# Attention pipeline one slot longer: transposes three and values four slots behind the scores

## The chip, the cores and the metric
The kernel runs on one core of one Trainium2 chip. The metric is the device time of one execution in microseconds.

## The reference
Two decoder layers over 64 sequences of 64 tokens with 128 features, in float32. Each sublayer ends in `x = layernorm(x + f(x))`:

```python
x = _layernorm(x + _L0_attn_ref(x, ...))          # causal attention with a position bias, 16 heads
x = _layernorm(x + _L0_xattn_ref(x, ctx, ctx, ...))  # gated matrix recurrence over the context, 8 heads
x = _layernorm(x + _L0_ffn_ref(x, ...))           # quantised input, ternary weights
x = _layernorm(x + _L1_attn_ref(x, ...))          # causal attention applied three times, same keys and values
x = _layernorm(x + _L1_xattn_ref(x, ctx, ctx, ...))  # cross attention
x = _layernorm(x + _L1_ffn_ref(x, ...))           # 8 experts, the best 2 per token
```

The three attentions compute `softmax(q k^T * scale + mask) v` per head, then a projection with `Wo` and a bias.

## The kernel before
The 4096 tokens are cut into 8 chunks of 4 steps; a step is 128 tokens, two sequences. Everything is written out by hand: each engine (TensorE, ScalarE, VectorE, GpSimd, SyncE) has its own instruction list, and semaphores tie them together.

All three attentions run through one software pipeline. `steps_of` (line 140) lists the steps (stage, chunk, round, t). Stage 0 is the first attention: steps 0 to 31 in order of chunks, which are segment 0. Stages 1 (three rounds) and 2 are mixed with each other in steps 32 to 159, segment 1, in four units of chunks. Between the segments lie the recurrent stage and the ternary layer, and behind segment 1 the blocks of the experts.

A slot n is what each engine does for one turn of its loop (`attention` in each engine's block):

- TensorE: `score(n)` (mask at line 762, scores at 775) into the four psS banks; `turn(n - LAG_T)`, eight transposes into psT (line 785); `mix(n - LAG_M)`, probabilities times values and row sums into psV (lines 800 and 806); then the items of the slot.
- ScalarE: `copied(n)` brings the scores to sS (line 1046); `exps(n - LAG_T)` (line 1051) writes PT; then its share of the items.
- VectorE: `peak(n)`, the row maximum (line 1286); `context(n - LAG_M)`, the reciprocal of the row sums and a product into q (lines 1292, 1293); its share of the items; and the normalisation (line 1182, or 1277 for gx) for an x or gx of the next slot.
- GpSimd: `shift(n)`, two subtractions of the maximum in place (line 586); the power of an out item of the slot before (line 578); the residual of an x item (line 572); sends of tokens to the experts' regions.

psT, psV and psX are single buffers. sS has four, PT three, the maxima three. `score(n)` waits until `copied(n-1)` is done, `turn(n)` until `exps(n-1)` and `shift(n)` are, `mix(n)` until `exps(n)` and `context(n-1)` are (semaphores copied, prob, shifted, ctx_done).

Items are the work of a whole chunk between the slots, placed by hand in `items_of` (line 171) as (phase, chunk number). Numbers 0 to 7 are stage 0, 8 to 15 stage 1, 16 to 23 stage 2. "x" transposes the normalised input (line 678), "ctx" the context, "k" and "q" (line 739) and "v" (line 687) are the projections, "out" (line 747) is the output projection, which VectorE adds to the residual (line 1197) and takes moments of; "gx", "gl" and "gr" (lines 696, 702, 708) are the experts' gate. Each item's matmuls go into psX, and an item waits until the one before has been taken from it (semaphore mix_free). An out item also waits for the context of its chunk's last step:

```python
pe.wait_ge(A["ctx_done"], LAST[gc] + 1)
```

In segment 0 the items of chunk c lie in slots 4c to 4c+3, out of the chunk before in slot 4c+3 (line 186). `SLOTS` says where each segment's loop ends: with `LAG_M` slots behind the last step in segment 0, at a fixed slot in segment 1.

Of the kernel before, what the change touches and what calls it, by code (L numbers as in the profile page):

```python
# [30 lines left out]
NCH = 8  # L31
# [41 lines left out]
def spread(ap, shape):  # L73
    return ap.broadcast_to(shape)
# [57 lines left out]
N_MID = NT  # L132
N_END = NT + 3 * NT + NT
N_LAST = N_END + 20
LAG_T, LAG_M = 2, 3
UNIT = 2 * TPC
UNITS = NCH // 2

# [32 lines left out]
def items_of():  # L171

    at = {n: [] for n in range(N_LAST)}
    start = {0: [("x", 0), ("ctx", 0), ("k", 0), ("v", 0), ("q", 0)], N_MID: [("x", 8), ("k", 8), ("v", 8), ("q", 8)]}

    def put(n, *what):
        at[n].extend(what)

    for c in range(NCH):
        n = TPC * c  # L180
        if c + 1 < NCH:
            put(n, ("x", c + 1))
            put(n + 1, ("k", c + 1), ("ctx", c + 1))
            put(n + 2, ("v", c + 1), ("q", c + 1))
        if c:
            put(n + 3, ("out", c - 1))
    put(N_MID + 2, ("out", NCH - 1))

    def unit(n, plan):
        for p, ph, g in plan:  # L190
            put(n + p, (ph, g))

    a, x = NCH, 2 * NCH
    n = N_MID
    unit(n, [(0, "x", a + 1), (0, "k", a + 1), (1, "v", a + 1), (2, "q", a + 1), (5, "bias", x),
             (6, "x", a + 2), (7, "k", a + 2), (8, "v", a + 2), (9, "q", a + 2),
             (12, "x", a + 3), (13, "k", a + 3), (14, "v", a + 3), (15, "q", a + 3), (23, "out", a)])
    n += 24
    for u in range(1, UNITS):
        new, c, old = a + 2 * u + 2, x + 2 * u - 2, x + 2 * u - 3  # L200
        unit(n, [(0, "k", c), (2, "v", c), (3, "x", c), (4, "out", a + 2 * u - 1), (5, "q", c), (7, "k", c + 1), (8, "x", c + 1)])
        if u > 1:
            unit(n, [(1, "gl", old), (6, "gr", old)])
        if u < UNITS - 1:
            unit(n, [(10, "v", c + 1), (12, "q", c + 1), (13, "x", new), (14, "k", new), (16, "out", c), (18, "gx", c), (19, "v", new),
                     (20, "gl", c), (21, "q", new), (22, "gr", c), (23, "x", new + 1), (25, "k", new + 1), (27, "out", c + 1),
                     (28, "v", new + 1), (29, "q", new + 1), (30, "gx", c + 1), (31, "out", a + 2 * u)])
        else:
            d, e = c + 2, c + 3
            unit(n, [(10, "v", c + 1), (12, "q", c + 1), (16, "out", c), (18, "gx", c), (20, "gl", c), (22, "gr", c),  # L210
                     (25, "k", d), (27, "out", a + 2 * u), (28, "v", d), (29, "k", e), (30, "x", d), (31, "q", d),
                     (32, "out", a + 2 * u + 1), (33, "v", e), (34, "x", e), (35, "q", e), (36, "out", c + 1), (38, "gx", c + 1),
                     (39, "gl", c + 1), (40, "out", d), (41, "gr", c + 1), (42, "gx", d), (43, "gl", d), (44, "out", e), (45, "gr", d),
                     (46, "gx", e), (47, "gl", e), (48, "gr", e)])
        n += 32
    return start, at


FIRST_ITEMS, ITEMS = items_of()


# [41 lines left out]
def decoder(nc, x_in, ctx_in, c32, c16, attn_w, ml_w, ffn_w, ffn_t, ffn_s, moe_c, moe_g, moe_w12, moe_w3, xg, yg, out):  # L263
# [3 lines left out]
    with ExitStack() as stack:  # L267
        def sb(name, shape, dt=F32):
            return stack.enter_context(nc.sbuf_tensor(name, shape, dt))

        def sem(name):
            return stack.enter_context(nc.semaphore(name))
# [22 lines left out]
        q = sb("q", [P, HELD, CW])  # L295
# [74 lines left out]
        def by_expert(a):  # L370
            return ofkeys(a, TPC * NEXP).rearrange("p (t g) -> p t g", t=TPC)

        gl, ge, gx = (by_expert(32 * k) for k in range(3))
# [20 lines left out]
        def ctx_of(c):  # L394
# [26 lines left out]
        M = {k: sem(f"m_{k}") for k in (  # L421
            "x_norm", "x_kept", "mix_full", "mix_free", "k_spread0", "k_spread1", "gate_abs", "gate_exp", "gate_ln", "gate_lf",
            "score", "decay", "prod", "turned", "turned_out", "ctx_full", "ctx_done", "nm", "enm", "ones",
            "pool", "summed", "stat", "rstd", "dve", "var")}
# [712 lines left out]
        def _(dve):  # L1137
# [4 lines left out]
            def normalise(c, u, s, prev):  # L1142

                dve.wait_ge(prev, c + 1)
                if not (isinstance(c, int) and c < 2):
                    dve.wait_ge(s["x_kept"], c - 1)
                for t in range(TPC):
                    n = c * TPC + t
                    ins = dve.tensor_scalar(xs[:, u, t * P:(t + 1) * P], xres[:, n, :], mv[:, n, 0:1],
                                            rstd[:, bass.ts(n, 1)], ALU.subtract, ALU.mult)  # L1150
                ins.then_inc(s["x_norm"], 1)
# [171 lines left out]
            def ml_prepare(c, u, ph):  # L1323
                n = c * NP_ + MP.index(ph) if ph in MP else None
                if ph == "norm":
                    normalise(c, u, M, A["rstd"])
                if ph == "lf":
                    dve.wait_ge(M["gate_ln"], c + 1)
                    dve.scalar_tensor_tensor(lf, pre[:, :, 8:16], 0.0, flog, ALU.min, ALU.subtract).then_inc(M["gate_lf"], 1)
                if ph in ("norm", "lf", "x"):  # L1330
                    return
                dve.wait_ge(M["mix_full"], n + 1)
                if ph == "v":
                    src = psX[:, :].rearrange("p (t b j d) -> p t b j d", t=TPC, b=2, j=4)
                    for h2 in range(2):
                        rows = slice(h2 * SEQ, (h2 + 1) * SEQ)
                        for b in range(2):
                            o = h2 * 32 + b * 16
                            ins = dve.tensor_copy(vm[rows, u, :, :, o:o + 16], src[rows, :, b, :, :])
                    ins.then_inc(M["mix_free"], 1)  # L1340
                elif ph == "pre":
                    dve.tensor_tensor(pre, psX[:, 0:64].rearrange("p (t g) -> p t g", t=TPC),
                                      spread(mlw[:, 48:64].unsqueeze(1), [P, TPC, 16]), ALU.add).then_inc(M["mix_free"], 1)
                    dve.wait_ge(M["mix_free"], n + 1)

                    dve.scalar_tensor_tensor(fabs, pre[:, :, 8:16], -1.0, pre[:, :, 8:16], ALU.mult, ALU.min).then_inc(M["gate_abs"], 1)
                elif ph == "cum":
                    chain.link(dve.tensor_copy(cum, psX[:, 0:32]))
                    dve.tensor_tensor(agate.rearrange("p (t g) -> p t g", t=TPC), pre[:, :, 0:8],
                                      cum.rearrange("p (t g) -> p t g", t=TPC), ALU.subtract).then_inc(M["mix_free"], 1)  # L1350
                elif ph == "a":
                    chain.link(dve.tensor_copy(aT, psX[0:32, 0:P]))

                    chain.link(dve.tensor_tensor_scan(MT, cst[0:32, C_RST:C_RST + P], aT, 0.0, ALU.add, ALU.max))
                    a4 = aT.rearrange("p (b k) -> p b k", b=2).unsqueeze(2)
                    d4 = cst[0:32, C_DEL:C_DEL + 8].unsqueeze(1).unsqueeze(3)
                    dve.tensor_tensor(abd[0:32, u, :, :, :], spread(a4, [32, 2, 8, SEQ]), spread(d4, [32, 2, 8, SEQ]),
                                      ALU.mult).then_inc(M["mix_free"], 1)
                else:
                    dve.tensor_scalar(negM[u], psX[:, 0:32].rearrange("p (t g) -> p t g", t=TPC), -1.0, None,  # L1360
                                      ALU.mult).then_inc(M["mix_free"], 1)
                    dve.wait_ge(M["mix_free"], n + 1)
                    dve.tensor_tensor(enm[u], negM[u], cum.rearrange("p (t g) -> p t g", t=TPC), ALU.subtract)\
                       .then_inc(M["nm"], 1)
# [312 lines left out]
```

## Time and profile before

| | us |
|---|---|
| median of 3 runs | 1267.77 |
| lowest, highest | 1267.41, 1276.27 |
| the profiled execution | 1273.04 |
| its span | 1270.7 |

The span is the time from the first to the last instruction of the core; the execution's own time is some 2 us longer. Rows of the timeline give start and duration in us; matmuls are pipelined, so the recorded end of one lies a little behind the start of the next. Segment 0 runs from about 21 to 198 us, segment 1 from about 487 to 1030. A number in square brackets behind a row is the idle time of the engine ahead of it, and what ended it.

### The profile page before, as it was taken

The numbers are of one execution on the slowest core, as the hardware profiler recorded it, in microseconds if no ns is written. First come the engines' busy times: TensorE is split into PE (matmuls) and PEld (weight loads), VectorE is DVE, ScalarE is ACT, GpSimd is POOL, SyncE is SP. The second block draws the span as 40 slices with busy tenths as digits, with TensorE's granted clock in tenths as the row PEclk, the third lists the DMA queues.
The fourth block names the chain that finished last, engine by engine and source line by source line (L and its number), as shares of the span: only waits on it lengthen the run. The fifth ranks groups of instructions, "written<-read, shape, count | busy, mean of one in ns | idle before, by whom it ended". The sixth has DMA issues, their size and how long they took to land.

```text
span 1270.7 us, 40017 instructions
## 1 busy us (share of the span) xinstructions
PE 1042.6 (82%) x16567; PEld 715.1 (56%) x16567; DVE 821.5 (65%) x2157; ACT 584.0 (46%) x840; POOL 643.4 (51%) x595
## 2 busy tenths in 40 slices
PE   5889888989997347999989998899988733999980
PEld 2556564555554333666666666666665632888870
DVE  2656564566666784877788787887777732555545
ACT  3666642332331005666756565666656300444434
POOL 5555440333335534666657576667767434444443
PEclk9999977788879567999999899999999855999995
DMA  6010001222222000000000000000002001222217
GB/s 190 20 36 19 12 10 68 81 98 101 92 79 93 0 1 1 4 3 3 3 3 18 5 13 9 13 9 10 13 11 76 31 21 49 58 58 58 59 32 198
DMA packets 49240, 52.64 MB, mean 41 GB/s; under 512 B 6564, under 2 KB 36773, under 8 KB 48822
## 3 DMA queue, kind: packets, MB, share of 16 engines
q1 hardware_dynamic: 35240, 24.05, 6.9%
q10 hardware_dynamic: 9504, 17.58, 3.6%
q0 software_dynamic: 4320, 8.47, 2.0%
q8 instruction: 134, 2.20, 0.7%
q14 instruction: 42, 0.34, 0.1%
HBM read 19.85 MB, written 28.58 MB: 38 GB/s over the span
## 4 chain that ended last, share of the span: by engine, by line
PE 53%; DVE 23%; ACT 8%; issue 7%; POOL 7%; DMA 2%; SPq 0%; ACTq 0%; POOLq 0%; DVEq 0%
PE psS L959 7%; PE psT L785 6%; PE psS L775 4%; DVE small L1286 4%; PE psV L800 4%; PE psV L973 4%; POOL sS L586 3%; PE psX L739 3%; ACT sS L1046 3%; PE psV L806 3%; DVE rec L1292 3%; PE psT L885 2%; PE psT L880 2%; PE psS L762 2%; ACT kv L1037 2%
## 5 line engine op out<-in xcount | busy, mean ns | idle before, releaser
L586 POOL TENSOR_TENSOR sS<-sS,small 128x512 f32<-128x512 f32 x320 | 327.1, 1044 | 264.1 <-DVE small L1286 263.3
L1286 DVE TENSOR_REDUCE small<-sS 128x16 f32<-128x1024 f32 x160 | 194.8, 1217 | 144.4 <-ACT sS L1046 142.9
L1046 ACT COPY sS<-psS 128x1024 f32<-128x1024 f32 x160 | 162.3, 1014 | 151.4 <-PE psS L775 151.1
L785 PE MATMUL psT<-cst,sS 128*128 128x128 f32 x1280 | 180.0, 285 | 0.7 <-ACT PT L1051 0.7
L785 PEld LDWEIGHTS psT<-cst,sS 128*128 128x128 f32 x1280 | 141.7, 144 | 62.5 <-issue 54.6
L1051 ACT ACTIVATE PT<-psT 128x1024 f32<-128x1024 f32 x160 | 164.9, 1031 | 9.4 <-PE psT L785 9.3
L1292 DVE RECIPROCAL rec<-psV 128x128 f32<-128x128 f32 x160 | 152.0, 950 | 8.6 <-PE psV L806 8.0
L800 PE MATMUL psV<-PT,kv 128*32 128x64 f32 x5120 | 106.5, 225 | 19.8 <-DVE q L1293 15.3
L665 POOL DMA_INDIRECT yg<-kv x71 | 68.9, 970 | 105.9 <-DVE kv L1525 104.0
L775 PE MATMUL psS<-kv,q 32*64 32x256 f32 x2560 | 113.3, 411 | 2.9 <-ACT q L1040 1.9
L800 PEld LDWEIGHTS psV<-PT,kv 128*32 128x32 f32 x5120 | 81.3, 111 | 48.4 <-issue 36.1
L806 PE MATMUL psV<-PT,cst 128*32 128x128 f32 x2560 | 101.5, 275 | 0.0
L959 PE MATMUL psS<-kv 128*128 x284 | 96.6, 463 | 0.6 <-DVE kv L1512 0.6
L636 POOL TENSOR_TENSOR small<-small,cst 128x32 f32<-128x32 f32 x8 | 43.3, 5417 | 76.2 <-DVE small L1400 76.2
L622 POOL DMA_INDIRECT xg<-early,vm x64 | 64.7, 1011 | 29.2 <-issue 15.7
L1518 DVE TENSOR_TENSOR kv<-kv,psS 128x342 f32<-128x342 f32 x71 | 36.3, 512 | 65.3 <-PE psS L959 65.3
L1126 ACT COPY kv<-psT 114x384 f32<-114x384 f32 x71 | 34.0, 478 | 78.8 <-PE psT L966 78.8
L973 PEld LDWEIGHTS psV<-w,kv 114*128 114x128 f32 x426 | 58.4, 191 | 15.6 <-issue 1.9
L806 PEld LDWEIGHTS psV<-PT,cst 128*32 128x32 f32 x2560 | 66.4, 111 | 0.2
L1094 ACT ACTIVATE sS<-psT 128x512 f32<-128x512 f32 x32 | 19.1, 597 | 102.2 <-PE psT L885 102.2
L739 PE MATMUL psX<-xT,wts 128*128 128x512 f32 x80 | 49.8, 707 | 16.0 <-ACT kv L1034 11.3
L973 PE MATMUL psV<-w,kv 114*128 x426 | 59.2, 275 | 1.4 <-ACT kv L1126 1.4
(199 smaller groups left out, 1736.3 us busy)
## 6 DMA issues: line engine op xcount, KB each, us to landing
xg<-filler ACTq DMA_DIRECT2D x66, 260.0 KB, 2.4
kv<-xg SPq DMA_DIRECT2D x71, 65.0 KB
kv<-in_w_e SPq DMA_DIRECT2D x1, 2736.0 KB, 10.2
xs<-in_x SPq DMA_DIRECT2D x8, 256.0 KB, 3.0
vm<-in_ctx SPq DMA_DIRECT2D x8, 256.0 KB, 3.4
early<-ctxT SPq DMA_DIRECT2D x64, 32.0 KB, 2.0
ctxT<-yg SPq DMA_DIRECT2D x8, 256.0 KB, 4.3
sS<-yg SPq DMA_DIRECT2D x8, 256.0 KB, 5.0
```

The costliest lines, as they stand in the source:

```text
L586: g.tensor_tensor(p, p, spread(rmax[n % 3][:, 8 * h:8 * h + 8].unsqueeze(2), [P, 8, SEQ]), ALU.subtract).then_inc(A["shifted"], 1)
L739: mm = pe.matmul(psX[:, :], wt[:, w:w + P], src, start=True, stop=True)
L775: mm = pe.matmul(psS[b * SEQ:(b + 1) * SEQ, i * CW:i * CW + 256].rearrange("p (a k) -> p a k", a=4), q[rows, w, o:o + SEQ], kbd[w][rows, : ...
L785: mm = pe.transpose(psT[:, j * P:(j + 1) * P], sS[:, n % 4, j * P:(j + 1) * P], ident)
L800: pe.matmul(psV[32 * i:32 * (i + 1), b * SEQ:(b + 1) * SEQ], vbd[gc % HELD][:, 2 * t + b, j, :], PT[:, n % 3, j * P + b * SEQ:j * P + (b + ...
L806: mm = pe.matmul(psV[32 * i:32 * (i + 1), P:2 * P], cst[:, C_ROW + 32 * o:C_ROW + 32 * (o + 1)], PT[:, n % 3, j * P:(j + 1) * P], start=o ...
L959: pe.matmul(pair[b % 2][:, h * CW:h * CW + HID], xTb[b % 2], w12[:, bass.ds(e * (2 * HID) + h * HID, HID)], start=True, stop=True).then_in ...
L973: mm = pe.matmul(psV[:, 0:P], hidT[b % 2][0:HC, p * P:(p + 1) * P], w3[:, bass.ds(e * (3 * P) + p * P, P)], start=p == 0, stop=p == 2)
L1046: act.copy(sS[:, n % 4, :].rearrange("p (i k) -> p i k", i=ROWS), sS_bank[:, :, 0:256]).then_inc(A["copied"], 1)
L1051: act.activation(PT[:, n % 3, :], psT[:, :], ACT.Exp).then_inc(A["prob"], 1)
L1286: dve.tensor_reduce(rmax[n % 3], sS[:, n % 4, :].rearrange("p (h k) -> p h k", h=16), AX.X, ALU.max).then_inc(A["peak"], 1)
L1292: a_chain.link(dve.reciprocal(rec[:, n % 2, :], psV[:, P:2 * P]))
```

## The change
Both lags grow by one: the transposes and the exponential come three slots behind the scores, mix and context four. Segment 0 so has one more slot (36 instead of 35), and out(7) moves to the last of them. In segment 1 most out items, and some x, q items behind them, move one slot later; others stay. The loop that places the items of segment 0 is not edited. VectorE gets a wait for the ones that GpSimd writes into vm ahead of the first values of the recurrent stage.

```diff
-LAG_T, LAG_M = 2, 3
+LAG_T, LAG_M = 3, 4
...
-    put(N_MID + 2, ("out", NCH - 1))
+    put(N_MID + 3, ("out", NCH - 1))
...
-             (12, "x", a + 3), (13, "k", a + 3), (14, "v", a + 3), (15, "q", a + 3), (23, "out", a)])
+             (12, "x", a + 3), (13, "k", a + 3), (14, "v", a + 3), (15, "q", a + 3), (24, "out", a)])
...
-        unit(n, [(0, "k", c), (2, "v", c), (3, "x", c), (4, "out", a + 2 * u - 1), (5, "q", c), (7, "k", c + 1), (8, "x", c + 1)])
+        unit(n, [(0, "k", c), (2, "v", c), (4, "x", c), (5, "out", a + 2 * u - 1), (6, "q", c), (7, "k", c + 1), (8, "x", c + 1)])
...
-                     (20, "gl", c), (21, "q", new), (22, "gr", c), (23, "x", new + 1), (25, "k", new + 1), (27, "out", c + 1),
-                     (28, "v", new + 1), (29, "q", new + 1), (30, "gx", c + 1), (31, "out", a + 2 * u)])
+                     (20, "gl", c), (21, "q", new), (22, "gr", c), (23, "x", new + 1), (25, "k", new + 1), (28, "out", c + 1),
+                     (28, "v", new + 1), (29, "q", new + 1), (30, "gx", c + 1), (32, "out", a + 2 * u)])
...
-                     (25, "k", d), (27, "out", a + 2 * u), (28, "v", d), (29, "k", e), (30, "x", d), (31, "q", d),
+                     (25, "k", d), (28, "out", a + 2 * u), (28, "v", d), (29, "k", e), (30, "x", d), (31, "q", d),
...
                 if ph == "v":
+                    if c == 0:
+                        dve.wait_ge(M["ones"], 3)
                     src = psX[:, :].rearrange("p (t b j d) -> p t b j d", t=TPC, b=2, j=4)
```

## Rows read from the trace of the kernel before
**Rows 1.** The page: busy us, share of the span and instructions of each engine.
```profile
PE 1042.6 (82%) x16567; PEld 715.1 (56%) x16567; DVE 821.5 (65%) x2157; ACT 584.0 (46%) x840; POOL 643.4 (51%) x595
```
**Rows 2.** Table of stretches: length, each engine's busy us, granted clock, DMA share, GB/s.
```profile
38.80:159.60 120.80, 105.88 (x2236) 70.08 (x2232) 75.68 (x151) 75.71 (x109) 63.75 (x64) 1.00 0.08 23
...
690.00:770.00 80.00, 74.08 (x1606) 49.77 (x1596) 62.65 (x126) 51.30 (x66) 55.05 (x55) 0.96 0.04 11
770.00:850.00 80.00, 73.33 (x1651) 51.15 (x1653) 64.82 (x149) 48.51 (x56) 51.92 (x51) 0.98 0.03 10
850.00:930.00 80.00, 71.88 (x1664) 49.20 (x1660) 63.91 (x134) 48.21 (x60) 53.60 (x53) 0.98 0.03 10
```
**Rows 3.** Timeline of slot 15 in segment 0: start, us, engine, line, operation.
```profile
96.07 1.09 PE L785 MATMUL psT<-cst,sS 128*128 128x128 f32 x8
...
97.09 0.65 PE L800 MATMUL psV<-PT,kv 128*32 128x64 f32 x32
...
98.11 1.16 PE L747 MATMUL psX<-wts,q 128*128 128x128 f32 x8
98.43 0.95 DVE L1292 RECIPROCAL rec<-psV 128x128 f32<-128x128 f32 x1
...
99.20 0.41 PE L762 MATMUL psS<-cmask 64*64 64x256 bf16 x8
99.41 0.29 DVE L1293 TENSOR_TENSOR q<-psV,rec 128x128 f32<-128x128 f32 x1
...
99.61 0.68 DVE L1197 TENSOR_TENSOR xres<-psX,xres 128x512 f32<-128x512 f32 x1
```
**Rows 4.** Line 785: its engine sat idle before it (us, times) until.
```profile
  POOL sS L586: 0.4, 1
```
**Rows 5.** Waits of TensorE over the span: us in total, times, longest.
```profile
PE psV L800 <- DVE q L1293: 15.3, 22, 2.0
...
PE psV L800 <- ACT PT L1051: 3.9, 2, 1.9
```
**Rows 6.** Timeline, slot 34, the last of segment 0: out(7).
```profile
196.26 0.29 DVE L1293 TENSOR_TENSOR q<-psV,rec 128x128 f32<-128x128 f32 x1
196.70 1.13 PE L747 MATMUL psX<-wts,q 128*128 128x128 f32 x8 [1.50 <-DVE q L1293]
```
**Rows 7.** Timeline, slot 31: behind out(6).
```profile
175.82 0.29 DVE L1293 TENSOR_TENSOR q<-psV,rec 128x128 f32<-128x128 f32 x1
...
176.77 1.12 PE L678 MATMUL psX<-cst,xs 128*128 128x128 f32 x4 [3.77 <-DVE xres L1197]
```
**Rows 8.** Timeline, slot 156: scores behind a q item.
```profile
985.25 0.69 PE L775 MATMUL psS<-kv,q 32*64 32x256 f32 x16 [0.87 <-ACT q L1040]
```
**Rows 9.** Timeline: gx(16) in slot 74, x(22) in slot 150, x(23) in slot 154.
```profile
648.35 0.63 PE L696 MATMUL psX<-cst,early 128*128 128x128 f32 x4 [1.96 <-DVE early L1277]
...
962.16 0.63 PE L678 MATMUL psX<-cst,xs 128*128 128x128 f32 x4 [0.87 <-DVE xs L1182]
...
979.96 0.63 PE L678 MATMUL psX<-cst,xs 128*128 128x128 f32 x4 [1.71 <-DVE xs L1182]
```
**Rows 10.** Timeline, slots 91 and 92: x(18) and the slot behind it.
```profile
717.85 0.65 PE L800 MATMUL psV<-PT,kv 128*32 128x64 f32 x32 [1.94 <-ACT PT L1051]
...
719.67 1.09 PE L678 MATMUL psX<-cst,xs 128*128 128x128 f32 x4 [0.74 <-DVE xs L1182]
...
722.35 1.97 PE L785 MATMUL psT<-cst,sS 128*128 128x128 f32 x8
```
**Rows 11.** Timeline, slots 161 to 163: the drain of segment 1.
```profile
1009.48 0.56 PE L712 MATMUL psX<-vm,moc 128*128 128x32 f32 x2
...
1010.93 1.08 PE L800 MATMUL psV<-PT,kv 128*32 128x64 f32 x32 [0.88 <-DVE q L1293]
...
1011.75 1.11 PE L806 MATMUL psV<-PT,cst 128*32 128x128 f32 x16
...
1015.25 1.85 PE L702 MATMUL psX<-mog,early 128*128 128x8 f32 x8 [0.77 <-ACT early L1001]
```

## The prediction
> **What bounds the kernel now.** I first read the page's engine shares: TensorE is busy for 82% of the span, VectorE for 65%, GpSimd for 51% [rows 1]. A share says little by itself, so I went to the stretches. In the first attention segment, from its second chunk on, TensorE is busy for 105.9 of 120.8 us at full granted clock; in the second segment it is busy for 72 to 74 of every 80 us, with the granted clock at 0.96 to 0.98 [rows 2]. Then the timeline of one slot: the transposes start at 96.07, the value matmuls at 97.09, the item of the slot at 98.11 and the next slot's mask at 99.20. They follow each other with no idle time, so the TensorE queue sets the length of a slot and every wait put into it is paid in full [rows 3].
>
> The change gives the scores one more slot to reach the transposes and the same for the value matmuls. So the question is where TensorE waits for that chain today. The view of line 785 says: once, for 0.4 us, where it waits for GpSimd's subtraction [rows 4]. The wait that does exist is ahead of the value matmuls, 15.3 us in 22 places, for VectorE's product (line 1293) [rows 5]. That one is not a lag: mix in a slot waits until the context of the slot before is done, because psV is a single buffer. Both move by one slot together, and VectorE still does peak, context and items in the same order. The longer pipeline has about 0.4 us to win.
>
> **The change, part by part.** Call the TensorE time at which a slot's value matmuls end its M.
>
> *A. Chunk ends of the first segment.* The loop that places out(c-1) at slot 4c+3 is left as it is. Its last step is 4c-1. With lag 3 its mix ran in slot 4c+2, a slot ahead; with lag 4 its mix runs in slot 4c+3 itself, and out waits on TensorE for ctx_done of that very step. What out waits for is the reciprocal and the product behind the value matmuls. In the slot shown M is 98.11 and the product starts at 99.41 and takes 0.29, so it ends at 99.70 [rows 3]. One place of the kernel before has exactly this coincidence, out(7) at slot 34: product from 196.26, matmul at 196.70, 0.15 after the product's end, and a wait of 1.50 us [rows 6]. So the wait is 99.70 + 0.15 - 98.11 = 1.74 us. It happens for out(0) to out(5): 6 x 1.74 = 10.4 us (9.0 if it is 1.50 each). Queued behind it are the item's own matmuls and then the next slot's score; nothing else lies ready in the queue to cover it. VectorE's next peak comes about 0.8 us later in relation to the scores, which the next slot's slack takes.
>
> out(6) in slot 31 meets a longer idle time that is already there: TensorE idles 3.77 us until 176.77 [rows 7]. There the new matmuls wait until the product ends (175.82 + 0.29), then take 1.13 [rows 6], then comes the addition. The next item starts 0.15 + 1.13 + about 0.2 later: 1.5 us (1.1 to 1.7). out(7), moved to slot 35, keeps its wait.
>
> *B. Drain of the first segment.* One more slot has to run before the recurrent stage can start: in slot 34 the last transposes now precede mix(30), and mix(31) waits for the context of 30. Transposes step by 1.02 (96.07 to 97.09), value matmuls by 1.02 (97.09 to 98.11) [rows 3], the wait is 1.50 [rows 6]: 3.5 us. It has no cover, since all other work of this segment is done; at least the 2.0 of matmuls is paid.
>
> *C. Fill of the first segment.* Each slot of the start has one step less of transposes or value matmuls. Those of slot 2 lay under a wait for ScalarE; only the 1.0 of slot 3 comes back: -1.0 us (0 to -2.0).
>
> *D. Collisions of items.* psX has one buffer, so a second item of a slot waits until the first is taken. Six out items of the second segment move into a slot that has a k or v already (slots 56, 84, 88, 116, 120, 148). The first item's matmuls end at M + 1.09 (99.20); VectorE takes them at the earliest behind its product, 99.61 + 0.68 = 100.29 [rows 3], plus 0.1 to reach TensorE. The second item waits 1.19 us: 6 x 1.19 = 7.1 us (4 to 9).
>
> *E. q and gr share slots 94 and 126:* gr waits until ScalarE has taken q. The nearest row is a score that waits 0.87 for the same copy [rows 8]: 2 x 0.87 = 1.7 us.
>
> *F. Normalisations that come closer to their out.* gx(17) and gx(19) come two slots after out instead of three, as gx(16) already does. There VectorE waits for GpSimd's power, which is queued behind its subtraction, and TensorE idles 1.96 us [rows 9]. Here a q matmul of about 1.06 lies in the slot between, so I take 0.9 each, 1.8 us (up to 3.9). x(22) gets as close as x(23) is: 1.71 instead of 0.87 [rows 9], 0.8 us.
>
> *G. Relief.* x(18) and x(20) move out of the slot with the long gate work. Their waits of 0.74 go [rows 10]: -1.5 us. The 1.94 ahead of the value matmuls in the same slot stays.
>
> *H. Fill and drain of the second segment.* Fill: -0.9 us, as in C. Drain: TensorE is free at 1010.04, now runs transposes (1.97 at the lower clock [rows 10]) and mix(158) (1.93, from 1010.93 to 1012.86), waits 1.5 for the product, and runs mix(159) (1.93): the gate matmul starts at 1017.4 instead of 1015.25 [rows 11]. 2.2 us (0 to 3.5). The wait for ones on VectorE costs nothing: GpSimd issues those memsets in slot 30 and the values come in slot 33.
>
> Sum: first segment 10.4 + 1.5 + 3.5 - 1.0 = 14.4; second 7.1 + 1.7 + 1.8 + 0.8 - 1.5 - 0.9 + 2.2 = 11.2. Together 25.6 us. The profiled span is 1270.7 and the profiled run 1273.0, which is 5.3 above the median of 1267.8. So: span 1296, profiled run about 1299, median 1293.4.
>
> **The rivals.** *The clock falls behind the new waits.* After the waits of 1.94 and 0.74 the transposes of the next slot take 1.97 instead of 1.09: the granted clock fell from 2.4 to 1.2 GHz [rows 3, 10]. The stretches around such falls have a mean clock of 0.96 to 0.98, a loss of 1.6 to 3.2 us in 80 [rows 2]. For it: the new waits of 1.74 are nearly as long as those. Against it: TensorE idles for 14.9 of the 120.8 us in the first segment's stretch, and its clock is 1.00 [rows 2]. If each of the seven chunk ends causes one fall, 7 x 1.6 = 11.2 more: 1304.6. The Trainium skill, TensorE: Matmul & The Clock Gate, section "HAM oscillation — how this bites in real kernels", prices a fall at half of the time spent at the lower clock; by that rule the stretch with mean 0.96 loses 3.2 us, and the trace agrees in that its transposes take 1.97.
>
> *The collisions of the second segment are absorbed.* For it: that segment has waits of its own, 1.94 and 1.96 us long [rows 9, 10], and one that lies behind a new wait would shrink by as much. If D to H come to nothing, 14.4 remain: 1282.2. Against it: the slots that get a second item are not the ones with these waits.
>
> *Not slower.* The other side is one mechanism: with another slot between scores and values VectorE's context is never late, and the 15.3 us ahead of the value matmuls go with the 3.9 behind the exponential [rows 5] and the 6.4 that the three falls of the clock cost (80 x (0.04 + 0.02 + 0.02) [rows 2]). 25.6 - 25.6 = 0: 1267.8. Against it: this wait is for the slot before, whatever the lag. It decides from 12.9 us of relief on, where the result comes under 1% slower.
>
> **How the numbers follow.** A measurement of this kernel tells about 1% (12.7 us) from no change. Chances: forecast 0.62, clock 0.17, absorbed 0.13, not slower 0.08. Slower by over 1%: 0.62 + 0.17 + 0.09 (the absorbed case lies 1.7 above the bound) = 0.88; within 1%: 0.04 + 0.06 = 0.10; faster 0.02. The range: below, the falls of today may go (6.4) and A, B, D, H be at their lower ends (1.4, 1.5, 3, 2.2), not all together: 12 off, 1281.5. Above, the clock case and some of the upper ends of F and H: 1308.
>
> **What would show it.** Right: six waits of TensorE line 747 on VectorE line 1293 of about 1.7 us between 50 and 165, chunks of 21.9 us there instead of 20.1 (120.8 / 6); waits of k and v matmuls (lines 739, 687) for VectorE line 1197 of about 1.2 us; line 696 with two more waits than before; line 785 waiting for GpSimd nowhere; the waits of line 800 about as before. Wrong: chunks of 20.1 us in the first segment (then A fails), line 800's waits gone (then the last rival holds), or more stretches with a clock under 1.00 between 40 and 170 (the first rival). The sum would be wrong above all if VectorE's product comes earlier behind M than in the slot that I read.

## The result and the profile after

| | before, us | after, us |
|---|---|---|
| median in one comparison (4 executions each) | 1272.02 | 1307.46 |
| lowest, highest | 1267.41, 1297.14 | 1303.79, 1310.26 |
| profiled execution | 1273.04 | 1310.26 |
| its span | 1270.7 | 1307.7 |

The changed kernel is slower: ratio 1.0298, with a 95% interval of 1.0245 to 1.0351. The ratio is taken from fast executions alone, so the 1297.14 of the kernel before is left out of it. The medians differ by 35.4 us and the profiled spans by 37.0; the prediction had 25.6.

The page's line of engine shares of the kernel after, to be read against [rows 1]:

```profile
PE 1060.2 (81%) x16567; PEld 727.8 (56%) x16567; DVE 817.7 (63%) x2157; ACT 584.8 (45%) x840; POOL 642.5 (49%) x595
```

The instruction counts are the same on all five engines: nothing was added but order and waiting. The table of stretches of the kernel after (start and end, length, each engine's busy us, granted clock, DMA share, GB/s), for the fill of segment 0, its loop, the recurrent stage and the loop of segment 1:

```profile
20.46:39.71 19.25, 14.02 (x149) 7.13 (x149) 6.32 (x7) 8.73 (x14) 7.31 (x7) 0.75 0.19 57
39.71:171.06 131.35, 106.44 (x2234) 70.15 (x2234) 75.66 (x150) 76.64 (x109) 65.23 (x65) 1.00 0.08 22
216.04:451.32 235.28, 207.72 (x1509) 123.12 (x1501) 144.69 (x512) 62.86 (x106) 78.86 (x45) 0.77 0.22 80
526.43:1025.07 498.64, 451.60 (x10232) 308.32 (x10232) 373.86 (x759) 309.96 (x374) 318.59 (x311) 0.98 0.04 12
```

The same stretches of the kernel before:

```profile
20.85:38.76 17.91, 13.90 (x205) 8.07 (x204) 6.46 (x7) 10.51 (x16) 7.31 (x7) 0.90 0.19 57
198.16:427.08 228.92, 197.67 (x1510) 114.86 (x1502) 143.10 (x512) 62.53 (x106) 79.16 (x45) 0.81 0.23 82
503.21:989.01 485.80, 447.96 (x10237) 305.58 (x10233) 379.75 (x761) 309.04 (x374) 318.66 (x310) 0.98 0.04 14
```

The clock column counts the time ahead of the first recorded change of the clock as full speed. In both fills that change comes some 2.5 us into slot 0, whose masks still took 0.64 us instead of 0.41, so 0.75 and 0.90 can be compared, but both are a little too high.

The loop of segment 0 (slots 4 to 27) took 120.88 us before and takes 131.35, with TensorE's busy time hardly changed against [rows 2] (106.44 and 105.88). Nearly all of the 10.47 us is idle time, and the clock is 1.00 in both. The whole difference, cut at the first matmul of a slot or stage:

| stretch | before | after | difference |
|---|---|---|---|
| up to slot 0 | 20.85 | 20.46 | -0.39 |
| fill of segment 0, slots 0 to 3 | 17.91 | 19.25 | +1.34 |
| slots 4 to 27 | 120.88 | 131.35 | +10.47 |
| slots 28 to 30 | 9.19 | 9.01 | -0.18 |
| slot 31 to the recurrent stage (drain) | 29.33 | 35.97 | +6.64 |
| recurrent stage | 228.91 | 235.28 | +6.37 |
| ternary layer | 59.62 | 59.40 | -0.22 |
| slots 32 to 35 | 16.51 | 15.71 | -0.80 |
| slots 36 to 156 | 485.80 | 498.64 | +12.84 |
| slot 157 to the experts, and these | 281.67 | 282.67 | +1.00 |

These add up to 37.1. The recurrent stage's code is untouched, so its 6.37 was a question for the experiments.

Where the waits are. Timeline of the kernel after: slot 15, the same one as in [rows 3]; then slots 31 and 34 to 35; then places in segment 1:

```profile
101.68 0.65 PE L800 MATMUL psV<-PT,kv 128*32 128x64 f32 x32
...
103.02 0.95 DVE L1292 RECIPROCAL rec<-psV 128x128 f32<-128x128 f32 x1
...
104.00 0.29 DVE L1293 TENSOR_TENSOR q<-psV,rec 128x128 f32<-128x128 f32 x1
...
104.44 1.13 PE L747 MATMUL psX<-wts,q 128*128 128x128 f32 x8 [1.67 <-DVE q L1293]
105.50 0.41 PE L762 MATMUL psS<-cmask 64*64 64x256 bf16 x8
...
187.51 2.05 PE L747 MATMUL psX<-wts,q 128*128 128x128 f32 x8 [4.36 <-DVE q L1293]
...
190.41 1.11 PE L678 MATMUL psX<-cst,xs 128*128 128x128 f32 x4 [0.85 <-DVE xres L1197]
...
211.26 0.65 PE L800 MATMUL psV<-PT,kv 128*32 128x64 f32 x32 [1.50 <-DVE q L1293]
...
213.84 1.61 PE L747 MATMUL psX<-wts,q 128*128 128x128 f32 x8 [1.49 <-DVE q L1293]
...
601.69 1.12 PE L739 MATMUL psX<-ctxT,wts 128*128 128x512 f32 x2 [1.08 <-DVE xres L1197]
...
613.79 1.22 DVE L1286 TENSOR_REDUCE small<-sS 128x16 f32<-128x1024 f32 x1 [2.18 <-ACT sS L1046]
...
618.14 0.63 PE L678 MATMUL psX<-cst,xs 128*128 128x128 f32 x4 [0.72 <-DVE xs L1182]
...
727.77 0.63 PE L696 MATMUL psX<-cst,early 128*128 128x128 f32 x4 [0.88 <-DVE early L1277]
...
765.36 0.41 PE L708 MATMUL psX<-vm,moc 128*128 128x32 f32 x2 [0.78 <-ACT q L1040]
...
998.78 0.63 PE L678 MATMUL psX<-cst,xs 128*128 128x128 f32 x4 [1.84 <-DVE xs L1182]
```

In slot 15 the value matmuls are followed by the reciprocal, the product, and only then by the output projection: the product ends at 104.29 and line 747 starts 0.15 later, as in [rows 6]. The mask of slot 16 lies behind it in the queue, so the slot is 5.80 us long instead of 4.09. There are six such places. The waits of TensorE over the span of the kernel after (us in total, times, longest), against [rows 5]:

```profile
PE psV L800 <- DVE q L1293: 18.9, 23, 2.0
...
PE psX L747 <- DVE q L1293: 15.8, 8, 4.4
...
PE psX L739 <- DVE xres L1197: 3.2, 3, 1.1
PE psX L687 <- DVE xres L1197: 3.2, 3, 1.1
```

Line 800's waits are the only ones on this chain worth winning, and they hardly changed. In [rows 5] they stand under two names: 15.3 us for the product and 3.9 for the exponential, 19.2 together. In the kernel after the two places of the 3.9 (slots 91 and 123) still wait, 1.98 and 1.99 us, but there the product comes last, so they stand in the 18.9.

### The profile page after: what moved, and what is told of

It reads as the page before. It is cut to its first block, busy times and chain, and to the rows that moved or that the text cites. A ratio compares the mean times of both kernels' runs of the same rounds, so it can differ in the third digit from the quotient of the medians.

```text
span 1307.7 us, 40018 instructions
## 1 busy us (share of the span) xinstructions
PE 1060.2 (81%) x16567; PEld 727.8 (56%) x16567; DVE 817.7 (63%) x2157; ACT 584.8 (45%) x840; POOL 642.5 (49%) x595
## 4 chain that ended last, share of the span: by engine, by line
PE 48%; DVE 23%; POOL 10%; ACT 9%; issue 8%; DMA 1%; SPq 0%; ACTq 0%; POOLq 0%; DVEq 0%
PE psS L959 7%; POOL sS L586 6%; DVE small L1286 5%; PE psT L785 5%; PE psS L775 4%; PE psV L973 4%; DVE rec L1292 3%; ACT sS L1046 3%; PE psV L800 3%; PE psX L739 3%; PE psT L885 3%; POOL xg L622 2%; PE psT L880 2%; PE psV L806 2%; PE psT L966 2%
## 5 line engine op out<-in xcount | busy, mean ns | idle before, releaser
L1292 DVE RECIPROCAL rec<-psV 128x128 f32<-128x128 f32 x160 | 151.9, 950 | 15.3 <-PE psV L806 15.0
L800 PE MATMUL psV<-PT,kv 128*32 128x64 f32 x5120 | 107.5, 226 | 19.8 <-DVE q L1293 18.9
```

What stands on the lines that cost most here:

```text
L800: pe.matmul(psV[32 * i:32 * (i + 1), b * SEQ:(b + 1) * SEQ], vbd[gc % HELD][:, 2 * t + b, j, :], PT[:, n % 3, j * P + b * SEQ:j * P + (b + ...
L1292: a_chain.link(dve.reciprocal(rec[:, n % 2, :], psV[:, P:2 * P]))
```

## The experiments

Each is compared with the kernel before on the same chip; intervals are 95%. None leaves work out; where work is added its result is not used.

### The chunk ends: out one slot later
```diff
+        if c >= 2:
+            put(n, ("out", c - 2))
...
-        if c:
+        if c == NCH - 1:
             put(n + 3, ("out", c - 1))
```
(On the kernel after; out lies behind the next chunk's x in slot 4c+4.)

> The changed kernel with out(0) to out(5) of the first segment one slot later, behind the x item of slot 4c+4. Theory (the chunk ends wait for the context of their own last step, 1.66 us six times): these waits go, and out waits about 0.7 us each for ScalarE's copy of x instead. Slots 7, 11, ... shrink from 5.80 to 4.09 - 1.09 = 3.00 us, slots 8, 12, ... grow from 3.59 to about 5.4. Six times -1.0 = -6 us against the changed kernel, so 1301.5. Rival (the loss of the first segment is a clock or a drift, not this wait): no change, 1307.

Measured: median 1294.69, ratio 1.0194 (1.0151 to 1.0238), against 1.0298 of the kernel after. Timeline, slot 12, behind a chunk end:

```profile
83.61 0.66 PE L681 MATMUL psX<-cst,xs 128*128 128x128 f32 x4
...
84.94 1.16 PE L750 MATMUL psX<-wts,q 128*128 128x128 f32 x8 [0.68 <-ACT xT L1024]
```

The wait for the product is gone, and 0.68 for the single buffer psX has come. The loop takes 124.59 us instead of 131.35; slots 28 to 30 take 1.26 more: 5.5 us won by step A's mechanism alone. The time fell by more than the expected 6: the medians, from two comparisons, differ by 12.8, the profiled spans by 14.5. Of those 14.5, 8.5 lie in the recurrent stage (226.82 against 235.28), which this edit does not touch.

### The two halves of the change
Items only, on the kernel after (so all items lie as in it, but out(7) as before):
```diff
-LAG_T, LAG_M = 3, 4
+LAG_T, LAG_M = 2, 3
...
-    put(N_MID + 3, ("out", NCH - 1))
+    put(N_MID + 2, ("out", NCH - 1))
```

> The kernel before with its lags of 2 and 3, but with the items of the second segment placed as in the changed kernel. Theory (six collisions at 1.15 us, gr behind q at 0.8 twice, gx at 0.9 twice, x(16) and x(22) at 0.7 and 0.9, less 0.74 twice): the second segment 10 to 13 us longer, the first unchanged: about 1279. Rival (the loss of the second segment comes from the longer lags): 1268.

Lags only, on the kernel before (so the items of segment 1 lie as in it; the added wait for the ones is in it too):
```diff
-LAG_T, LAG_M = 2, 3
+LAG_T, LAG_M = 3, 4
...
-    put(N_MID + 2, ("out", NCH - 1))
+    put(N_MID + 3, ("out", NCH - 1))
```

> The changed kernel with the items of the second segment where they were before. Theory: the first segment as in the changed kernel (six waits of 1.66 us); in the second the collisions go, but six out items (slots 55, 83, 87, 115, 119, 147) now follow the value matmuls of their own last step and wait 1.7 us each, 10 us, about what the collisions cost: 1304 to 1308. Rival (moving the items was the costly part): 1295 or less.

Measured: items only 1285.08, ratio 1.012 (1.0053 to 1.0187); lags only 1305.11, ratio 1.028 (1.0229 to 1.0331). A row of the waits of items only (its rows of lines 739 and 687 for line 1197 are the same as those of the kernel after), and one of the timeline (slot 55) of lags only:

```profile
PE psX L708 <- ACT q L1040: 1.6, 2, 0.8
```

```profile
594.41 1.13 PE L747 MATMUL psX<-wts,q 128*128 128x128 f32 x8 [1.66 <-DVE q L1293]
```

Items only leaves segment 0 at 120.88 and makes slots 36 to 156 longer by 7.9 us with the very waits of the kernel after: they are collisions of items and have nothing to do with the lags. Its median is 6 us above the expected 1279; the profiled execution, with 1280.18, is not. Lags only has segment 0 at 131.20, and in segment 1 the unmoved outs wait 1.66 or 1.67 (slots 55, 87, 119) and 1.49 (83, 115, 147): that segment is 11.0 longer, as against 12.8 when they are moved. Moving an out one slot exchanges a wait of 1.5 to 1.7 for a collision of 1.1 and its followers, which is why the edits of the items do not soften the lags: 1.028 and 1.0298 are not told apart.

### Which of the two lags
```diff
-LAG_T, LAG_M = 3, 4
+LAG_T, LAG_M = 2, 4
```

> The changed kernel with the transposes two slots behind the scores as before (lags 2 and 4). Theory: the waits ahead of out(0) to out(5) depend on the values' lag alone and stay at 1.66 us; the fill gets its transposes of slot 2 back and is 1.5 us shorter, and the drain is shorter by one set of transposes, 1.0 us: 1304 to 1305. Rival (the later transposes cause the loss): near 1270.

Measured: 1294.56, ratio 1.0201 (1.0151 to 1.025). Timeline, slots 7 and 8, and three stretches, the fill, the loop of segment 0 and the recurrent stage:

```profile
58.59 1.13 PE L747 MATMUL psX<-wts,q 128*128 128x128 f32 x8 [1.66 <-DVE q L1293]
...
61.08 1.97 PE L785 MATMUL psT<-cst,sS 128*128 128x128 f32 x8
```

```profile
20.65:37.80 17.15, 12.86 (x158) 7.18 (x157) 5.66 (x7) 9.71 (x16) 7.31 (x7) 0.90 0.20 64
...
37.80:170.47 132.67, 107.75 (x2232) 71.15 (x2232) 76.50 (x150) 76.59 (x109) 65.32 (x65) 0.99 0.08 22
...
213.82:436.98 223.16, 190.40 (x1509) 114.37 (x1501) 145.11 (x512) 62.11 (x106) 79.48 (x45) 0.84 0.23 85
```

The lag of the values alone makes the waits at the chunk ends. One of the six, in slot 7, was followed by a fall of the clock: the transposes behind it take 1.97 us instead of 1.09, the loop's clock is 0.99, and the loop takes 132.67 us, 1.3 more than in the kernel after. The lag of the transposes costs the fill 2.1 us (19.25 against 17.15) and the drain 1.6. The median is lower than expected by more than that; in the profiled execution that is the recurrent stage, at 223.16 with a clock of 0.84.

### The fill: transposes in the place where they had been
```diff
+                    if seg == 0 and n == 2:
+                        for j in range(8):
+                            pe.transpose(psT[:, j * P:(j + 1) * P], ident, ident)
```

> The changed kernel with eight transposes of the identity into psT in slot 2, where the kernel before has its first real transposes; their result is overwritten. Theory (the fill is longer because TensorE idles there and stays at 1.2 GHz until 40 us instead of 33): slots 0 to 3 together take 17.2 to 17.9 us instead of 19.3, 1.3 to 2 us less. Rival (the missing step leaves a gap that work cannot close): 19.3 us or more, since the extra transposes only add.

Measured: 1300.09, ratio 1.0259 (1.0177 to 1.0341). Three timelines of TensorE from slot 2 on: before, after, and after with the transposes.

```profile
29.63 1.74 PE L785 MATMUL psT<-cst,sS 128*128 128x128 f32 x8
31.30 2.03 PE L687 MATMUL psX<-wts,xT 128*64 128x64 f32 x32
...
36.72 1.09 PE L785 MATMUL psT<-cst,sS 128*128 128x128 f32 x8
```

```profile
30.75 2.03 PE L687 MATMUL psX<-wts,xT 128*64 128x64 f32 x32 [1.44 <-ACT ctxT L1023]
34.16 2.07 PE L739 MATMUL psX<-xT,wts 128*128 128x512 f32 x2 [1.38 <-ACT kv L1034]
...
37.81 1.97 PE L785 MATMUL psT<-cst,sS 128*128 128x128 f32 x8
```

```profile
29.46 1.09 PE L820 MATMUL psT<-cst 128*128 128x128 f32 x8
30.98 1.20 PE L687 MATMUL psX<-wts,xT 128*64 128x64 f32 x32 [0.42 <-ACT ctxT L1026]
...
35.57 1.09 PE L785 MATMUL psT<-cst,sS 128*128 128x128 f32 x8
```

In the kernel before, the clock falls in slot 2 as well (line 687 takes 2.03 us), but it is back by the transposes of slot 3, which take 1.09. In the kernel after, TensorE idles 1.44 us in slot 2, and line 739 and the transposes of slot 3 still run at 1.2 GHz (2.07 and 1.97 us). With eight transposes whose result nobody reads, everything behind slot 0 takes its 2.4 GHz duration, the clock of the fill is 1.00 instead of 0.75, and the fill takes 16.13 us instead of 19.25, less than the 17.2 to 17.9 expected. This is one profile; the four profiles with both lags and no such transposes have 0.73 to 0.75. So step C's work was hidden, and with it the clock came back sooner. The Trainium skill (TensorE: Matmul & The Clock Gate, section "PE-mode transpose") states that the full clock does not engage for transposes. The traces here do not agree: the transposes above take 1.09 us at the upper level and 1.97 at the lower, and eight added ones went with 1.00 instead of 0.75.

### The recurrent stage: is it a consequence?
Theory: whatever delays or idles the end of segment 0 makes the recurrent stage draw a lower clock. Rival: its length varies from execution to execution.

In VectorE's slot 34, in the first kernel behind context(31), in the second ahead of it:
```diff
+                    if seg == 0 and n == N_MID + LAG_M - 1:
+                        for _ in range(5):
+                            a_chain.link(dve.tensor_reduce(tmp2[:, 0:16], ctxT[:, 0:1024].rearrange("p (h k) -> p h k", h=16), AX.X, ALU.max))
```

> The kernel before with five maxima over 1024 columns of the context (1.22 us each, into an unused tile) on VectorE ahead of out(7), so that the recurrence starts 6.1 us later and behind a longer idle time of TensorE; nothing else differs. Theory (a later start behind a longer wait lowers TensorE's clock in the recurrence, 235 instead of 229 us in the changed kernel): the recurrence, from its first mask matmul to the first matmul of the ternary layer, takes 233 to 236 us, the whole 1278 to 1281. Rival (its length differs from execution to execution whatever comes ahead): 223 to 230 us, and the whole 1272 to 1275.

> The kernel before with the five maxima of 1.22 us on VectorE ahead of the last context of the first segment, so that TensorE idles 6.1 us longer (7.6 instead of 1.5) just before the recurrence. Theory (what the clock does is drawn anew in each execution, and the idle time itself is all that is added): the recurrence takes 223 to 233 us, the same as without the idle time, and the whole 1274 to 1278. Rival (a longer idle time here lowers the clock in what follows, as 1286 us with the maxima one instruction later suggest): 1284 or more.

Both on the kernel before. Measured: 1286.24, ratio 1.0161 (1.0076 to 1.0246), and 1279.58, ratio 1.004 (0.9992 to 1.0089). The maxima of the first and the wait behind them, the idle time of the second, and the second's recurrent stage:

```profile
195.29 6.23 DVE L1307 TENSOR_REDUCE tmp<-ctxT 128x16 f32<-128x1024 f32 x5
...
205.01 1.08 PE L678 MATMUL psX<-cst,xs 128*128 128x128 f32 x4 [3.92 <-DVE xs L1149]
```

```profile
201.28 2.05 PE L747 MATMUL psX<-wts,q 128*128 128x128 f32 x8 [7.05 <-DVE q L1293]
```

```profile
203.92:441.53 237.61, 210.13 (x1510) 122.74 (x1502) 144.57 (x512) 62.88 (x106) 78.77 (x45) 0.76 0.22 79
```

The first did not do what I wanted: the recurrent stage started at 198.16 all the same and met the delay of 6.1 us in its own second step (it took 234.4 us with it), and segment 1 had 5.3 more at a lower clock; its interval overlaps the second's. The second is the clean one: TensorE idles 7.05 us where it idled 1.50 [rows 6], 5.5 more, and the time grows by about 5 (0.004 x 1270; by the interval -1 to +11). On average over ten executions the idle stretch costs about itself, but the median of 1279.58 lies between the theory's 1274 to 1278 and the rival's 1284, and the one profile, with 237.61 us the longest recurrent stage of all, looks like the rival's. So this experiment bounds the effect and does not exclude it.

### Both kernels once more

> The kernel before, unchanged, profiled again. Theory (the length of the recurrence and the clock differ between executions): the recurrence takes 223 to 227 us instead of 228.9, and the stretches at full clock of the first segment repeat to 0.1 us. Rival: 228 to 230 us again.

> The changed kernel, unchanged, profiled again. Theory (as for the kernel before): the recurrence takes 224 to 232 us instead of 235.3; the first segment's six waits are 1.66 us again, and its drain is again 6 to 7 us longer than before. Rival (the change makes the recurrence longer each time): 234 to 237 us.

No edit. Times 1281.44 and 1308.91. The recurrent stage and the loop of segment 1, first of the kernel before, then of the kernel after:

```profile
201.35:434.37 233.02, 203.45 (x1509) 118.80 (x1502) 144.98 (x512) 62.57 (x106) 79.32 (x45) 0.79 0.22 81
...
510.78:996.53 485.75, 447.86 (x10237) 305.42 (x10233) 379.60 (x761) 309.17 (x374) 318.64 (x310) 0.98 0.04 14
```

```profile
216.68:449.88 233.20, 205.26 (x1510) 120.30 (x1502) 144.51 (x512) 62.67 (x106) 79.04 (x45) 0.78 0.22 81
...
526.75:1022.86 496.11, 448.50 (x10233) 305.83 (x10233) 375.10 (x759) 310.25 (x374) 319.34 (x311) 0.98 0.04 12
```

Here both drew the same recurrent stage (233.02 and 233.20), longer than I expected for either (223 to 227, 224 to 232), and the spans differ by 28.7 us (1306.9 - 1278.2). Over all profiled executions, kernels whose values lag by three slots had 225.9, 228.8, 228.9, 231.3, 232.9 and 233.0 us in it, those whose values lag by four 223.2, 224.6, 226.8, 229.9, 233.2 and 235.3 (the two with a delay left out). The means are 230.1 and 228.8, the longer lag's the shorter: no part of the 6.37 us of the first pair is shown to be the change's.

### What the kernel before still had to give
[rows 9] show that gx(16), two slots behind its out, waits 1.96 us for its normalisation. The first of three kernels puts gx one slot later, and v in its place:

```diff
-(18, "gx", c), (19, "v", new),
+(18, "v", new), (19, "gx", c),
```

> The kernel before with gx(16), gx(18), gx(20) one slot later (75, 107, 139), and v(12), v(14) one slot earlier in their place. Theory (GpSimd's power lies behind its subtraction, so an item that needs the normalisation two slots behind its out waits 1.96 us, and one that comes three slots behind does not): three waits of 1.96 us go, 5.9 us, and perhaps falls of the clock behind them: 1259 to 1262. Rival (the wait moves to the gate's matmuls, which now follow in the next slot): 1266 to 1268.

> As g1_gx, and out(9), out(11), out(13) change places with x(16), x(18), x(20), which come one slot later. Theory (the changed kernel lost the waits of 0.74 us ahead of x(18) and x(20) by the same move): 1.5 us less than g1_gx. Rival: VectorE's additions and moments of out now lie in the slot whose values already wait 1.94 us for VectorE, and that wait grows by up to 2 us twice: up to 2 us more than g1_gx.

> g1_gx with eight transposes of the identity into psT in slot 1, between k(1) and ctx(1), where TensorE waits 1.97 us for VectorE; their result is overwritten. Theory (the wait of slot 1 is what lets the clock fall at 30 us, in the changed kernel as before; work in its place keeps it at 2.4 GHz, as e6_fill had it): slots 0 to 3 take 16.0 to 16.5 us instead of 17.9, and the whole 1257 to 1260. Rival (the fall comes from what lies ahead of slot 0, and slot 2's work was what mattered): 17.9 us or more, the whole as g1_gx.

All on the kernel before. The first: 1260.84, ratio 0.9951 (0.9904 to 0.9998). With x(16), x(18) and x(20) also moved one slot, behind out(9), out(11) and out(13), the second: 1265.43, ratio 0.9935 (0.988 to 0.9991). The first with eight idle transposes in slot 1, the third: 1265.2, ratio 0.9968 (0.9921 to 1.0014). Timeline, slot 75 of the first; then the waits of line 696 in the kernel before and in the first; then the fill of the first, and transposes in it:

```profile
661.15 0.63 PE L696 MATMUL psX<-cst,early 128*128 128x128 f32 x4
```

```profile
PE psX L696 <- DVE early L1277: 21.6, 6, 13.2
```

```profile
PE psX L696 <- DVE early L1277: 16.1, 4, 13.1
```

```profile
20.68:40.59 19.91, 17.17 (x207) 9.21 (x206) 6.46 (x7) 10.68 (x16) 7.31 (x7) 1.00 0.16 51
```

```profile
31.32 1.97 PE L785 MATMUL psT<-cst,sS 128*128 128x128 f32 x8
```

Most of the waits of 1.96 are gone (5.5 of 5.9 us), and the time fell by about 6 us (0.0049 x 1270). The profile shows less of it in one place: the loop of segment 1 takes 483.68 us instead of 485.80. The second is not told from the first. In the third the fill took 17.24 us, where 16.0 to 16.5 was expected: its transposes and projections run at the upper level, but the wait ahead of the q matmuls grew from 1.37 to 1.80 us. Its interval contains 1, so its gain is not shown. The first two beat the kernel before by about half a per cent, with the intervals ending just under 1.

The fill of the first is the case where the clock column misleads: it says 1.00, because the first recorded change comes late in it, while its rows have the lower level's durations (1.97 for the transposes) for three quarters of it. It is the longest fill, with 19.9 us.

## Why the prediction was partly right

**What bounds.** The reading held: the TensorE queue sets the slot, the transposes never waited for GpSimd worth speaking of, and the waits ahead of line 800 stayed whatever the lag was (19.2 us before, 18.9 after).

**A, chunk ends: right.** Six waits of 1.66 or 1.67 where 1.74 was predicted, the loop longer by 10.47 us where it said 10.4, chunks of 21.89 (131.35 / 6). The product came 0.07 earlier behind the value matmuls than in the slot that I read.

**out(6) and B, drain: the waits right, the sum a little short.** 1.5 + 3.5 = 5.0 predicted. The new wait of B is 1.50, and out(7) kept its own (1.49). The drain grew by 6.64 us in the first pair and by 4.99 (36.74 - 31.75) between the two kernels run once more, but there the kernel before had the lower clock (0.67 against 0.72), so the 4.99 agrees with the prediction by luck. At equal clocks it is the kernel before against lags only, 34.93 - 29.33 = 5.6:

```profile
168.83:198.16 29.33, 20.50 (x332) 16.77 (x328) 17.88 (x44) 7.98 (x11) 7.84 (x9) 0.77 0.05 20
```

```profile
180.65:215.58 34.93, 22.87 (x388) 18.59 (x385) 19.53 (x46) 9.01 (x12) 7.84 (x9) 0.77 0.04 17
```

B took its matmuls at the durations of slot 15, which ran at full clock; the drain does not.

**C, fill: this step failed.** The prediction had the fill give back 1.0 us (0 to 2.0); it got longer. The fill of the kernels with both lags took 18.99 to 19.29 us in four profiles, the kernel before and those with its fill 17.84 to 19.90 in seven (middle one 18.63): +0.6 by the middles, +1.34 in the first pair. The step counted instructions and called their cover a wait for ScalarE; it left out what their absence does to the clock, which came back later (0.73 to 0.75 in those four, 0.90 to 0.91 in six of the seven; in the seventh, the first kernel with gx moved, the clock rose only late). With idle transposes in their place the fill is 16.13, which is even 1.8 below the kernel before. The values' part of C was right: with only their lag grown, the fill is 0.76 shorter (17.15), at the same clock of 0.90.

**D, collisions: right.** Six of 1.08 where 1.19 was predicted; slots 55 and 56 together grew by 1.15.

**E, F, G:** q and gr 0.78 twice (0.87 predicted); gx 0.88 twice (0.9); x(22) 1.84 (1.71), which its neighbour slot 151 gave back with 0.6 less; the waits of 0.74 gone, as said. Missed: x(16), now in slot 60, waits 0.72. Its out lies four slots ahead as before; its normalisation has come to stand behind a row maximum that itself waits 2.18 us for ScalarE. The loop of segment 1 was predicted at +9.9 (7.1 + 1.7 + 1.8 + 0.8 - 1.5); it is +10.35 between the two kernels run once more, at equal clocks (0.98), and +12.84 in the first pair.

**H:** the fill of segment 1 -0.80 (-0.9 predicted); its drain, from slot 157 to the experts, +0.38 in the first pair and +1.22 in the second, instead of 2.2. The step put the new transposes, value matmuls and wait end to end at the lower clock; part of them lay under waits that were there already.

**The sum.** Between the two kernels run once more it is 28.7 against 25.6. Of that 2.8 lie in stretches that the change doesn't touch (start 0.64, recurrent stage 0.18, ternary layer 0.79, experts 1.19); 25.9 remain, in which C's miss of 0.4 (-0.60 between these two) and x(16) stand against H's drain. So 25.9 beside 25.6 is partly luck: the misses of C, the drain and H have different signs. At like clocks the executions agree: with a mean clock of 0.881 before has 1283.23 and after 1310.26, with 0.886 before has 1278.88 and after 1307.44 and 1307.48, 27.0 and 28.6 apart. All executions say the same: over the 39 of the kernel before that the ratios use, the time falls by about 1 us for every 0.001 of mean clock (a straight line, scatter 2.0 us), and the five of the kernel after lie 23.0 to 29.4 us above that line, 27.5 on average. This is an estimate, 1.9 us above the sum.

**The rest of the 35 to 37: the second step that failed.** The first pair compares a kernel before at a mean clock of 0.891 with a kernel after at 0.881. In it the recurrent stage has +6.37, the drain 1.6 more and segment 1 2.5 more than in the second pair. Step "span 1296" priced everything outside the edited slots at the kernel before's own profile, that is at its own draw of the clock, and so put the recurrent stage at nothing without a reason; its median of 1293.4 further rests on three executions, 1267.77 in the middle, while those that the ratios use had medians of 1268 to 1276 in the later comparisons. By the line above, some 8 of the medians' 35.4 us (35.4 - 27.5) go with the clock. What lowers it is open: nine executions with both lags and no added transposes (the kernel after and lags only) had 0.878 to 0.889, the kernel before 0.868 to 0.900 in 55, of which 28 lie above 0.889. The runs show a cause in the fill only (9.6 us at the lower level instead of 3.6, some 0.002 of the mean clock); the rest can be chance or an effect of the lag, and no experiment separates them.

**The rivals.** The clock rival named 1304.6, near the measured median, but as a mechanism it fails: it wanted a fall at every chunk end, and the loop runs at 1.00 in the kernel after, in its repetition, in lags only and in the one with the added transposes. Of thirty such waits in five profiles one was followed by a fall (values only, slot 7), which cost 1.3 us. Absorbed collisions: refuted by the six waits of 1.08 and the +10.35 of segment 1. Not slower: refuted, line 800 waits as long as before.

## What to carry to other kernels

A longer software pipeline wins only what its stages wait for today; look up that number first (here 0.4 us), and then every place where another list of work is tied to a step's number, because an item that needs a step's output must move with the lag or it pays the consumer's whole latency (1.66 us, six times). If a buffer is single, moving the item lands it on another one: the wait turned into a collision of 1.1 us. Compare two profiles only after setting aside untouched stages: one of 230 us of unchanged code differed by 6 us between them.

## What the runs showed of the hardware

The recurrent stage, unchanged code, took 223.2 to 235.3 us in twelve profiles. At a granted clock of 0.84 it took 223.16, at 0.76 (the kernel with the idle time ahead of it) 237.61. With the two levels of 1.2 and 2.4 GHz the time at the lower one is twice the missing share: 0.32 x 223.16 = 71 us and 0.48 x 237.61 = 114 us. So 43 us more at the lower level went with 14.5 us of length, a third. By the Trainium skill (TensorE: Matmul & The Clock Gate, section "HAM oscillation — how this bites in real kernels") half of the time at the lower level is lost. TensorE's busy time agrees with that (190.40 to 210.13, 19.7 us for 43), the length does not; probably part of the slower work lies under waits for other engines, which no run here separates.

The missing transposes of the fill, a wait of 1.44 us in their place, went with 9.6 us at the lower level (0.25 x 19.25 x 2) instead of 3.6 (0.10 x 17.91 x 2), while of thirty waits of 1.66 or 1.67 us at the chunk ends of segment 0 twenty-nine left the clock at 1.00 and one did not. The same length of wait went with both, so here the length alone did not decide; no experiment separates what did.
